# First attention: the next turn's transposed context is issued ahead of this turn's plain context

### Which function is being tuned?

```python
vis_key = jnp.einsum('bsc,dc->bsd', vis_features, W_vk) + b_vk
lang_key = jnp.einsum('bnc,dc->bnd', lang_features, W_lk) + b_lk
vis_value = jnp.einsum('bsc,dc->bsd', vis_features, W_vv) + b_vv
lang_value = jnp.einsum('bnc,dc->bnd', lang_features, W_lv) + b_lv
attn = jax.nn.softmax(jnp.einsum('bsd,bnd->bsn', vis_key, lang_key) * scale, axis=-1)
lang_attended_vis = jnp.einsum('bsn,bnc->bsc', attn, lang_value)
vision_attended_lang = jnp.einsum('bsn,bsc->bnc', attn, vis_value)
projected = jnp.einsum('bsn,bnc->bsc', attn, vision_attended_lang)
return lang_attended_vis + projected
...
x = x + jnp.tanh(g_xattn[0]) * _L0_xattn_ref(_layernorm(x, axis=-1), ctx_1024, ...)
```

### What was edited?

The two parts of `load` become `keys` (transposed) and `sides` (plain) with the order of issue turned: the keys of tile n+1 are issued ahead of the sides of tile n. The waits keep the same condition for each transfer: the keys of tile n wait for n-1 scores, the sides of tile n for n-1 products. The transfers, their sizes, the buffers and the other engines' programs stay as they are. The order before was keys 2, sides 2, keys 3, sides 3, ...; it is now keys 2, keys 3, sides 2, keys 4, sides 3, ..., keys 15, sides 14, sides 15.

```diff
-        def load(sync, i, u):
-
-            sync.wait_ge(s_sc, 2 * i + u - 1)
+        def keys(sync, i, u, count):
+
+            sync.wait_ge(s_sc, count)
             vin.keys(sync, 2 * i + u, u)
+
+        def sides(sync, i, u):
+
             sync.wait_ge(s_A, 2 * i + u - 1)
             vin.sides(sync, 2 * i + u, u)
...
             @block.sync
             def _(sync):
-                with sync.Fori(1, TURNS) as i:
-                    for u in range(2):
-                        load(sync, i, u)
+                keys(sync, 1, 0, 1)
+                with sync.Fori(1, TURNS - 1) as i:
+                    keys(sync, i, 1, 2 * i)
+                    sides(sync, i, 0)
+                    keys(sync, i + 1, 0, 2 * i + 1)
+                    sides(sync, i, 1)
+                keys(sync, TURNS - 1, 1, 2 * TURNS - 2)
+                for u in range(2):
+                    sides(sync, TURNS - 1, u)
                 consts.load(sync)
```

### Where does the old version spend its time?

How to read it: one execution, slowest core, us unless ns; L and a number is a source line. 1 busy time by engine, 2 the same in 40 slices (tenths; PEclk the granted TensorE clock), 3 DMA queues, 4 the chain that set the end, 5 groups by cost and what they waited for, 6 DMA issues and landing times. The chain is left out here.

```text
span 1513.1 us, 37808 instructions
## 1 busy us (share of the span) xinstructions
PE 1221.7 (81%) x13724; PEld 778.8 (51%) x13725; DVE 979.3 (65%) x2219; ACT 630.2 (42%) x1023; POOL 435.4 (29%) x376
## 2 busy tenths in 40 slices
PE   4788885596289789999999999999999999935883
PEld 3365553364145445555555555555555555633652
DVE  5365557321778657877878878778778788575333
ACT  2111114243225445555555555555555555631331
POOL 0000004575122224224233233242242332004662
PEclk9899996698569989999999999999999999957997
DMA  7588975597327977887787787788877877130113
GB/s 202 168 261 274 285 218 161 143 223 183 90 101 160 252 140 158 149 160 156 152 172 156 159 160 156 160 158 154 161 157 150 172 157 153 23 84 22 40 38 91
DMA packets 275677, 232.90 MB, mean 154 GB/s; under 512 B 64769, under 2 KB 260617, under 8 KB 275500
## 3 DMA queue, kind: packets, MB, share of 16 engines
q1 hardware_dynamic: 270332, 221.90, 64.8%
q0 software_dynamic: 4480, 8.01, 2.3%
q10 hardware_dynamic: 816, 2.36, 0.4%
HBM read 180.51 MB, written 51.81 MB: 154 GB/s over the span
## 5 line engine op out<-in xcount | busy, mean ns | idle before, releaser
L1489 DVE TENSOR_REDUCE at_mx<-at_psR 112x1 f32<-112x500 f32 x768 | 481.3, 671 | 45.1 <-PE at_psR L1312 22.8
L1412 ACT ACTIVATE at_prob<-at_psS 128x896 f32<-128x896 f32 (+1 forms) x384 | 352.1, 917 | 177.5 <-PE at_psS L1352 173.5
L1312 PE MATMUL at_psR<-all_kst,at_qmx 96*128 96x500 bf16 x768 | 264.8, 388 | 26.8 <-POOL at_qmx L1562 10.7
L1352 PE MATMUL at_psS<-at_qst,all_kst 120*128 120x112 bf16 (+1 forms) x3072 | 218.0, 214 | 8.5 <-DVE at_qst L1504 7.9
L1370 PE MATMUL at_psO<-at_prob,at_val 128*17 128x112 f32 x6144 | 222.9, 263 | 0.6 <-ACT at_prob L1412 0.5
L1352 PEld LDWEIGHTS at_psS<-at_qst,all_kst 120*128 120x128 bf16 (+1 forms) x3072 | 180.9, 100 | 59.0 <-issue 31.2
L1551 POOL TENSOR_TENSOR at_kparts<-at_krest,at_zeros 128x500 bf16<-128x500 f32 x90 | 112.1, 1246 | 335.2 <-DVE at_krest L1482 335.2
L1370 PEld LDWEIGHTS at_psO<-at_prob,at_val 128*17 128x17 f32 x6144 | 125.0, 97 | 125.5 <-issue 104.5
L1428 ACT COPY at_val<-at_psR 128x256 f32<-128x256 f32 (+2 forms) x224 | 73.3, 342 | 231.5 <-PE at_psR L1320 231.5
L1320 PE MATMUL at_psR<-all_c_wvT,at_ctxT 128*128 128x128 f32 (+1 forms) x768 | 124.4, 285 | 19.4 <-DVE at_mx L1489 18.6
L1320 PEld LDWEIGHTS at_psR<-all_c_wvT,at_ctxT 128*128 128x128 f32 (+1 forms) x768 | 101.6, 191 | 68.9 <-DVE at_mx L1489 65.4
(11 more groups left out here) (264 smaller groups left out, 1480.3 us busy)
## 6 DMA issues: line engine op xcount, KB each, us to landing
all_kst<-k_parts SPq DMA_DIRECT2D x96, 375.0 KB, 6.8
k_parts<-at_kparts SPq DMA_DIRECT2D x270, 125.0 KB
vi_side<-in_ctx SPq DMA_DIRECT2D x32, 768.0 KB, 7.3
vi_ctxT<-in_ctxT SPq DMA_DIRECT2D x16, 1500.0 KB, 10.2
all_kst<-k_parts SPq DMA_DIRECT2D x96, 250.0 KB, 7.5
at_ctxT<-in_ctxT SPq DMA_DIRECT2D x32, 750.0 KB, 5.2
all_kst<-k_parts SPq DMA_DIRECT2D x96, 125.0 KB, 8.2
ff_w<-in_L_w SPq DMA_DIRECT2D x32, 256.0 KB, 6.7
```

Source lines behind the costliest of these rows:

```text
L1312: last = nc.tensor.matmul(R[:, 0:KT], qmx[w][:, PW * p:PW * p + P], kst[w][0:SR, p, KT * i:KT * i + KT], start=True, stop=True)
L1352: last = nc.tensor.matmul(psS[0:n, j % 2, p // 4, PW * (p % 4):PW * (p % 4) + PW], kst[u][:, p, P * j:P * j + n], qst[u][:, PW * p:PW * p ...
L1412: nc.scalar.activation(prob[j % 2][0:n, :].rearrange("p (a q) -> p a q", a=2), psS[0:n, j % 2, :, 0:QW // 2], ACT.Exp).then_inc(s_exp, 1)
L1489: v.reduce_max(mx[:, i, p:p + 1], R[0:PW, 0:KT], axis=AX_X).then_inc(freed, 1)
```

### How long did it take before?

| | before |
|---|---|
| time, median of 3 | 1508.79 us (1508.2 to 1518.36) |
| the profiled execution's own time | 1514.83 us |
| its span | 1513.1 us |
| PE busy | 1221.7 us (81%) |
| DVE busy | 979.3 us (65%) |
| ACT busy | 630.2 us (42%) |
| DMA, mean over the span | 154 GB/s |
| L317 PE, scores of the first attention | 54.5 us busy, x192, 29.7 us idle before it, most of it <-DMA ctxT 16.1 |
| L369 PE, product with the plain context | 66.0 us busy, x768, 0.0 idle before it |

### Did it help?

Faster: a run takes 1.1% less time than it did.

| | before | after |
|---|---|---|
| time, median of 4 | 1509.03 us (1508.20 to 1518.36) | 1493.96 us (1493.27 to 1494.61) |
| ratio to before, 95% interval | | 0.9887 [0.9856, 0.9919] |
| the profiled execution's own time | 1514.83 us | 1494.61 us |
| its span | 1513.1 us | 1492.8 us |
| third to sixteenth scores, start to start | 146.41 us | 130.38 us |

The kernel became 15.1 us faster. The profiled executions lie 20.3 us apart, 5 us more than the medians, as the one of before was 5.8 us above its median; so the spans are not compared, only the stage. Every median and ratio is over the executions in the chip's usual state: in one experiment two of ten, over 1.5% above its fastest, are left out.

A forecast was written before the change was run, and what follows sets the result against it. It took compute, 10.06 us a turn, as the bound, with DMA just below at 10.0. Of 15.6 us above compute roughly 5 would stay, leaving 10: 1508.8 - 10 = 1499 us, 8 times in 10 between 1494 and 1506.

The forecast's parts named there:

- The mechanism of the wait: First attention: every second turn's scores wait for a transposed context queued behind the plain one; nearly all waits should go.
- no transfer in front: First attention's queue: the transposed context, issued after the plain one, had two transfers to wait through; the change leaves nothing in front.
- a release six microseconds sooner: First attention: the transposed context is released at the end of the scores two turns earlier, leaving some 17 us.
- about 11 us: Before the change: time from the transposed context's issue at 106.46 us to the scores that need it.
- the clock's term: First attention: four late scores at the lower clock, 1.4 to 1.7 us each, counted as staying, roughly 5 us.
- the 15.6: Third to sixteenth scores: the us above the 130.8 us that compute alone would need for 13 turns.
- its case for a slower kernel: First attention: products wait in place of scores, late arrivals lower the clock more often; about 1512 us, no separate chance.
- No reserve: First attention's DMA: 3.11 MB a turn at 311 GB/s makes 10.0 us, just below the 10.06 of compute.
- The forecast rival: First attention: transfers already at full rate, the plain context becomes late, its products wait; about 1512 us, no separate chance.

### Why was the prediction wrong?

The forecast was 1499 us, within 1494 to 1506, as 10 us less than 1508.8. Measured were 1493.96 us, 15.1 us less than before; the time lies just under the range, and the gain is half as large again as forecast.

**Main cause of the measured outcome.** In every turn the transposed context, which is needed first, had been queued behind the plain context, which is needed later. Right behind it, it took 10.3 us from issue to landing. The one issued at 106.46 us had 9.3 us until its scores would have started unhindered (105.69 + 10.06 = 115.75), and they started 1.1 us late, after a gap of 2.17 us instead of 1.07. With the order alone turned, and the transfer still released by the products, it left 10.9 us ahead of its scores and landed in 6.2 us: the waits were gone and the stretch from the third to the sixteenth scores fell from 146.41 to 130.31 us; the full change has 130.38. The Trainium skill says of such a queue ("DMA: Bandwidth & Descriptors", Queues, rings and completion order) that on each DMA engine descriptors are consumed in ring order. The landing times, 10.3 us right behind the plain context and 6.2 us without it, agree.

**The mechanism of the wait was right.** The prediction said that the scores of every second turn wait for a transfer queued behind another, and that nearly all of that would go. Six waits of 16.1 us went to none, and the turn fell to 10.03 us where 10.06 had been read from an unhindered one. Of the two reasons that it gave, no transfer in front and a release six microseconds sooner, the first is enough by itself: with the order turned and the release left with the products no score waited. The prediction's "about 11 us" from issue to scores was too long for the turns that wait: it was 9.3 to the unhindered start, less than the 10.3 of the landing, which is why these scores were late.

**The step that failed is the clock's term.** The prediction counted four late scores at the lower clock "as staying, roughly 5 us of the 15.6". Three of the four lie inside the stretch and cost 4.8 us there; the fourth begins where it ends, so its 1.7 us lie outside the 15.6. None stayed: all 14 scores took 2.73 or 2.74 us and the granted clock was 1.00 (2.4 GHz) from 60 to 200 us. With this term at zero the sum would have been 15.6 us; the stretch gave 16.0 and the median 15.1. The four slow scores had all stood behind a gap of 1.96 us or more on TensorE, most of them a wait for the transposed context, so they were a part of the price of lateness. The prediction had the link itself, in its case for a slower kernel (late arrivals lower the clock more often), but did not use it in its sum, where the late arrivals go. When a spare reduce on VectorE put gaps of 2.4 to 2.7 us back into the changed kernel, with no wait for the DMA, five of seven such scores took 4.05 to 4.43 us again, and none of the six behind 1.07 us did. The Trainium skill ("TensorE: Matmul & The Clock Gate", What's actually happening) puts it thus: "the default state is throttled, and activity releases the throttle." The changed kernel agrees: without the gaps its granted clock was 1.00 through the stage.

**The two terms add up.** Waits beyond the usual 1.07 us made 10.6 us of the 16.0, and the lower clock 5.1. With 16 idle transposes put into the gaps of the kernel before, two slow scores inside the stretch went, and the two turns from each to the scores after next took 21.38 us instead of 23.04 and 21.82 instead of 23.27, so most of their 1.70 us each was gained although the transfers stayed late. The stretch as a whole shrank by 0.6 us only, as another slow score came up behind a gap of 1.85 us that wasn't filled and the transposes themselves held up the last scores.

**"No reserve" on the DMA was wrong as well.** The prediction took 311 GB/s at a full DMA share as the limit, and 10.0 us a turn. With 250 KB more in every turn the engines moved 329 to 341 GB/s between 60 and 180 us, and no turn became longer. It stood in no term of the sum; the low end of the range, 5 us below the forecast against 7 us above, may owe to it. The forecast rival, a plain context that becomes the late one, did not come: the products with it did not wait, as it had about 16 us for a landing of 6.1 us.

### What carries over to other kernels?

Issue transfers in the order in which their data is needed, not in the order in which the loop body names them; if two of one turn leave together, the one with the nearer deadline goes first. When a change takes idle gaps out of TensorE's work, look at whether the stretches at the lower clock stand behind those gaps, and if so count them to the gain. Filling the gaps is no substitute for mending the late transfer: the waits stayed, a slow score came up behind another gap, and the filling took time of its own, so that 0.6 us of 16 was gained.

### What was unexpected of the hardware?

- Gaps of 1.85 to 2.7 us on TensorE, in every second turn of 10 to 12 us, were followed by the lower clock in some turns but not in all: in the changed kernel with a spare reduce on VectorE in every second turn, 2.61 us at 72.22 and 2.68 us at 164.16 were followed by scores of 2.73 us, and 2.68 us at 93.94 by one of 4.43. What decides between them stays open.
- A DMA share of 1.00 was not a ceiling, and the share does not tell the rate: 0.96 to 1.01 went with 303 to 318 GB/s in the changed kernel, 1.05 to 1.08 with 307 to 323 GB/s when the order was turned but the release left with the products, and 1.04 to 1.10 with 329 to 341 GB/s when 250 KB more were moved in every turn; the turns were the same in all three.
